# Moving the router's LayerNorm, transposes and logits into the attention's pipeline in a four-layer transformer kernel

## Chip, cores and metric

The kernel runs on one core of a Trainium2 chip. Its metric is the device time of one execution in microseconds (us).

## What is computed

Four layers, each `x = x + attention(layernorm(x))` and then `x = x + ffn(layernorm(x))`, on tokens of shape (4, 512, 256), fp32. Layers 0, 1 and 3 have a cross attention with 16 heads over 64 context keys, layer 2 a local attention over the same context. Each ffn is a mixture of 8 experts of which each token takes 2; the router in front of it is the part that the change touches:

```
def _layernorm(x, axis=-1, eps=1e-05):
    m = jnp.mean(x, axis=axis, keepdims=True)
    v = jnp.var(x, axis=axis, keepdims=True)
    return (x - m) / jnp.sqrt(v + eps)
...
        gate_logits = jnp.einsum('bnd,de->bne', x, gate_w)
        gate_probs = jax.nn.softmax(gate_logits, axis=-1)
        top_k_probs, top_k_idx = jax.lax.top_k(gate_probs, TOP_K)
```

Layers 1 and 2 add a bias to the logits. Layers 0, 2 and 3 then gather tokens by expert and run only the chosen experts; layer 1 runs all its experts on all tokens. Layer 3 limits how many tokens an expert takes.

## The kernel before

The 2048 tokens stay in SBUF as the tensor `x`, 16 tiles of 128 tokens. The program is a list of stages, and each stage gives one function for each of the five queues: `sync` (SyncE, direct DMAs), `gpsimd`, `scalar`, `vector`, `tensor`. The order of the instructions on an engine is the order in which they are written; between engines only semaphores hold. A signal is named `s_...`, `wait_ge` waits for it, `then_inc` raises it. For each layer the stages are attention, router, experts.

**Attention** (layers 0, 1, 3). It starts by loading four 256x256 weights and the biases (L439 to L445) and splitting them into high and low parts. Then `pipeline` runs the steps. A unit is two tiles, 256 tokens, so there are 8 units (`UNITS`). Step `s` (from -3 to 8; `s = 2 * i + k - 1`) works on several units at once: statistics and normalisation of unit s + 3 (L744 to L764, and `rstd` on GpSimd, L466), queries of s + 2 (L577), scores and softmax of s + 1 (L531, L719, L721, L651, L727, L729), the division by the sums on GpSimd (L486), transposes of the probabilities of s (L546), then for s - 1 the product with the values (L562, "PV" below), its split on ScalarE and VectorE (L661 and L692 on `headsT`), the output product (L602, L604) and the update of `x` (L787). The steps of i = 1 and 2 are in a hardware loop, the others are written out. One step takes one unit further. In the last two steps, 7 and 8, the pipeline runs empty: PV and output product of units 6 and 7 only.

**Router** (all layers). It waits for the attention's last update of `x`, loads `router_w`, and then runs its front, by four blocks of 512 tokens (four tiles): VectorE takes statistics (L956, L959, L961), GpSimd raises the variance to the power -1/2 (L878), VectorE normalises into `xn` (L969), TensorE transposes (L913), ScalarE copies the transposes out of PSUM into `route_xT` (L939), TensorE computes the logits, 128x8 a tile (L901, and L904 where there is a bias). TensorE's order is transposes of block i + 1, then logits of block i. VectorE copies all logits out of PSUM (L975), and from there on a chain of small VectorE instructions picks experts and places. Where tokens are gathered later, one DMA stores all of `xn` to DRAM (L870). `xn`, `route_xT` and the statistics lie in `arena`, the tensor that the attention's own tensors share.

**Layer 1's experts.** Their weights are loaded from the moment at which the attention's last update of `x` is done (L1841, L1842). ScalarE and VectorE split the first two of them beside the router (L1893, L1888, called from the router's `scalar` and `vector`), and the VectorE part stands ahead of the copy of the logits (L975).

## Time and profile before

| | |
|---|---|
| time, median of 3 runs | 1998.76 us (1993.4 to 1999.66) |
| the profiled execution's own time | 2001.38 us |
| its span, first to last instruction | 1999.6 us |
| TensorE busy (matmul) | 1582.7 us, 79% |
| VectorE busy | 1448.8 us, 72% |
| ScalarE busy | 873.4 us, 44% |
| GpSimd busy | 502.5 us, 25% |
| granted TensorE clock, mean | 0.873 of full |

Busy shares are of the whole span. Times within a trace are us from the start of the span. A clock of 1.00 is 2.4 GHz, one of 0.50 is 1.2 GHz. The four routers start at about us 170, 659, 1012 and 1521. The trace splits an fp32 matmul into several records, so counts of records are larger than counts of instructions in the program.

### The profile page before, as it was taken

How to read it: one execution, taken by the hardware profiler on the slowest of the kernel's cores; microseconds unless marked ns; L12 is line 12 of the kernel's file. 1: busy time of each engine (PE TensorE's matmuls, PEld its weight loads, DVE VectorE, ACT ScalarE, POOL GpSimd, SP SyncE). 2: the span in 40 equal slices, each digit the busy share in tenths (PEclk: the TensorE clock that was granted, in tenths of full speed). 3: DMA queues.
4: the chain of work that ended last, by engine and by line, in shares of the span. 5: the costliest groups of instructions: out<-in, count | busy, mean ns of one | idle time of the engine just before them, and what ended most of it. 6: DMA issues, size and time to landing. Idle time of an engine off the chain costs nothing.

```text
span 1999.6 us, 33308 instructions
## 1 busy us (share of the span) xinstructions
PE 1582.7 (79%) x10588; PEld 1466.3 (73%) x10588; DVE 1448.8 (72%) x2914; ACT 873.4 (44%) x1701; POOL 502.5 (25%) x596
## 2 busy tenths in 40 slices
PE   3887299997588788886772999994797289999993
PEld 3676299997477777775572999993686189999993
DVE  4874788885877466666437788876874679898985
ACT  2441266664244221222212676652442167676761
POOL 2421144442243000000001344431422113332320
PEclk8997599998799689997755999996997599999997
DMA  2001467773200200000013777743001356666754
GB/s 74 1 0 43 154 226 245 247 230 106 72 0 1 79 22 0 0 0 0 1 42 119 239 233 249 246 143 111 1 0 43 118 185 231 220 230 218 244 193 145
DMA packets 176547, 235.67 MB, mean 118 GB/s; under 512 B 18280, under 2 KB 120828, under 8 KB 176444
## 3 DMA queue, kind: packets, MB, share of 16 engines
q1 hardware_dynamic: 165212, 203.74, 31.9%
q0 software_dynamic: 11232, 30.69, 4.4%
q8 instruction: 49, 0.80, 0.2%
q14 instruction: 54, 0.44, 0.1%
HBM read 210.66 MB, written 23.72 MB: 117 GB/s over the span
## 4 chain that ended last, share of the span: by engine, by line
PE 55%; DVE 19%; issue 11%; ACT 5%; POOL 4%; DMA 3%; SPq 1%; DVEq 0%; POOLq 0%; ACTq 0%
PE psum L1399 11%; PE psum L1401 11%; PE psum L1400 11%; PE psum L1849 3%; PE psum L1850 3%; PE psum L1851 3%; PE psum L901 3%; POOL probs L486 3%; DVE x L1777 2%; PE psum L2059 2%; PE psum L562 2%; PE psum L913 1%; DVE w_parts L1641 1%; POOL kbd L493 1%; DVE h_parts L1665 1%
## 5 line engine op out<-in xcount | busy, mean ns | idle before, releaser
L1399 PE MATMUL psum<-xT_parts,w_parts 128*128 128x256 f32 x1024 | 300.4, 293 | 38.8 <-DVE xT_parts L1647 29.8
L1401 PE MATMUL psum<-xT_parts,w_parts 128*128 128x256 f32 x1024 | 297.0, 290 | 0.0
L1400 PE MATMUL psum<-xT_parts,w_parts 128*128 128x256 f32 x1024 | 297.0, 290 | 0.0
L1633 DVE TENSOR_TENSOR w_parts<-arena,w_parts 128x512 fp32r<-128x512 f32 x368 | 237.3, 687 | 67.3 <-ACT w_parts L1510 64.2
L1399 PE MATMUL psum<-w_parts,h_parts 128*128 128x256 f32 x936 | 272.3, 291 | 2.2 <-DVE w_parts L1641 2.2
L1401 PE MATMUL psum<-w_parts,h_parts 128*128 128x256 f32 x936 | 265.3, 283 | 0.0
L1400 PE MATMUL psum<-w_parts,h_parts 128*128 128x256 f32 x936 | 265.3, 283 | 0.0
L1510 ACT CAST w_parts<-arena 128x512 fp32r<-128x512 f32 x368 | 209.9, 623 | 113.2 <-DMA arena<-in_L_ffn_gate_w 38.7
L1399 PEld LDWEIGHTS psum<-xT_parts,w_parts 128*128 128x128 f32 x1024 | 204.4, 200 | 44.9 <-issue 20.5
L1400 PEld LDWEIGHTS psum<-xT_parts,w_parts 128*128 128x128 f32 x1024 | 204.4, 200 | 0.0
L1401 PEld LDWEIGHTS psum<-xT_parts,w_parts 128*128 128x128 f32 x1024 | 204.1, 199 | 0.0
L1641 DVE TENSOR_TENSOR w_parts<-arena,w_parts 128x512 fp32r<-128x512 f32 x276 | 178.2, 685 | 9.6 <-ACT w_parts L1521 9.1
L1399 PEld LDWEIGHTS psum<-w_parts,h_parts 128*128 128x128 f32 x936 | 179.8, 192 | 2.6 <-issue 2.4
L1521 ACT CAST w_parts<-arena 128x512 fp32r<-128x512 f32 x276 | 160.9, 632 | 44.2 <-PE psum L1401 40.9
L1400 PEld LDWEIGHTS psum<-w_parts,h_parts 128*128 128x128 f32 x936 | 180.2, 192 | 0.0
L1401 PEld LDWEIGHTS psum<-w_parts,h_parts 128*128 128x128 f32 x936 | 179.9, 192 | 0.0
L1383 POOL DMA_INDIRECT ys_scratch<-arena,rows_now x117 | 142.7, 1220 | 73.0 <-POOL rows_now L1379 53.3
L1665 DVE TENSOR_TENSOR h_parts<-arena,h_parts 128x512 fp32r<-128x512 f32 x220 | 150.0, 687 | 2.8
L1369 POOL DMA_INDIRECT arena<-xn_scratch,ids_now x117 | 131.1, 1121 | 72.5 <-POOL ids_now L1365 54.8
L486 POOL TENSOR_TENSOR probs<-probs,inverse 128x1024 f32<-128x1024 f32 x48 | 91.3, 1902 | 209.5 <-DVE inverse L729 209.5
L531 PE MATMUL psum<-kbd,qT 128*128 128x512 f32 (+1 forms) x288 | 98.3, 453 | 27.5 <-DVE probs L721 13.9
L1379 POOL COPY rows_now<-pair_rows 128x2 int32 (+3 forms) x69 | 25.3, 367 | 333.9 <-ACT arena L1588 232.8
(343 smaller groups left out, 3519.7 us busy)
## 6 DMA issues: line engine op xcount, KB each, us to landing
arena<-in_L_ffn_w SPq DMA_DIRECT2D x92, 512.0 KB, 4.8
arena<-in_L_ffn_W SPq DMA_DIRECT2D x92, 512.0 KB, 5.7
arena<-in_L_ffn_gate_w SPq DMA_DIRECT2D x46, 512.0 KB, 4.7
arena<-in_L_ffn_up_w SPq DMA_DIRECT2D x46, 512.0 KB, 5.8
arena<-in_L_ffn_down_w SPq DMA_DIRECT2D x46, 512.0 KB, 5.2
y_back<-ys_scratch SPq DMA_DIRECT2D x48, 256.0 KB, 3.8
xn_scratch<-arena SPq DMA_DIRECT2D x3, 2048.0 KB, 7.5
arena<-in_L_ffn_b SPq DMA_DIRECT2D x23, 128.0 KB, 3.7
```

The costliest lines, as they stand in the source:

```text
L486: g.tensor_tensor(p, p, inverse[n].unsqueeze(2).to_broadcast([P, HEADS, KEYS]), ALU.mult)\
L531: t.matmul(bank(c), qT[k % 2][za][:, c, n * P:(n + 1) * P], kbd[zb][:, c, bass.ds(b, 1), :].rearrange("p a n -> p (a n)"), start=(za, zb) ...
L1369: g.indirect_dma_start(out=x_rows[:, s.u, n, :], out_offset=None, in_=xn_rows, in_offset=bass.IndirectOffsetOnAxis(ap=ids_now[:, s.u, n:n ...
L1383: g.indirect_dma_start(out=ys, out_offset=bass.IndirectOffsetOnAxis(ap=rows_now[:, s.u, n:n + 1], axis=0), in_=y_rows[:, s.u, n, :], in_of ...
L1399: t_eng.matmul(o, ah, bh, start=first, stop=False)
L1400: t_eng.matmul(o, ah, bl, start=False, stop=False)
L1401: return t_eng.matmul(o, al, bh, start=False, stop=last)
L1510: a.copy(in_parts[m][s.u][0].rearrange("p c f -> p (c f)")[:, quarter(q)], raw_in[m][s.u][:, quarter(q)])\
L1521: a.copy(out_parts[s.u * lead][0].rearrange("p c o -> p (c o)")[:, q * 512:(q + 1) * 512], raw_out[s.u][:, q * 512:(q + 1) * 512]).then_in ...
L1633: ins = v.tensor_tensor(lo, raw_in[m][s.u][:, quarter(q)], hi.bitcast(FP32), ALU.subtract)
L1641: ins = v.tensor_tensor(lo, raw_out[s.u][:, part], hi.bitcast(FP32), ALU.subtract)
L1665: v.tensor_tensor(h_cols(s, 1, p), of, h_cols(s, 0, p).bitcast(FP32), ALU.subtract).then_inc(s_hsplit.sem, 1)
```

## The change

The router's front becomes a class, `RouterFront`, whose pieces the attention calls.

- In the attention of layers 0, 1 and 3, step s also takes the statistics of unit s - 2 after its update (VectorE, `statistics` and `variance`), GpSimd computes from them the factor and the shift (`inverse`, three instructions where there was one), and ScalarE normalises (`normalise`, Identity with scale and bias, where VectorE did it). Unit 7 comes after the last step.
- TensorE transposes blocks 0 and 1 in step 7 and block 2 in step 8, and computes the logits of blocks 0 and 1 in step 8 ahead of the output product of unit 7. Logits of block 2, transposes and logits of block 3 follow after the pipeline. ScalarE copies the transposes in between.
- `router_w` and the router's bias are loaded at the start of the attention's queue on SyncE. `xn` is stored by four DMAs, one a block.
- In layer 2, whose attention is another, the same pieces run in the router stage, one unit after the other: the statistics of unit u + 1 may be taken early, but `variance` of u + 1 waits until GpSimd has finished `inverse` of u.
- `xn`, `route_xT` and the statistics move out of `arena` to places beyond the attention's tensors. The hardware loop in `pipeline` is gone: all steps are written out.

```diff
+            shared.enter_context(nc.sbuf_tensor("under_token_rows", [P, ARENA + W_PARTS + H_TOKEN_ROWS], FP32))
+            token_rows = shared.enter_context(nc.sbuf_tensor("token_rows", [P, 64], FP32))
+            shared.enter_context(nc.sbuf_tensor("under_xn", [P, H_XN - H_TOKEN_ROWS - 64], FP32))
+            xn = shared.enter_context(nc.sbuf_tensor("xn", [P, TILES, D], FP32))
+            route_xT = shared.enter_context(nc.sbuf_tensor("route_xT", [P, 2, DC, 4 * P], FP32))
...
-                for i in (-1, 0):
-                    for k in range(2):
-                        step(i, k)
-                with eng.Fori(1, B - 1) as i:
-                    for k in range(2):
-                        step(i, k)
-                for i in (B - 1, B):
+                for i in range(-1, B + 1):
                     for k in range(2):
                         step(i, k)
...
                     wait_all(sp, x_before)
+                front.load(sp)
...
+                    if has(s - 2):
+                        front.inverse(g, s - 2)
...
+                    if s == UNITS - 1:
+                        t.wait_ge(*s_sub(TILES))
+                        front.transposes(t, 0)
                     if has(s):
                         transpose_probs(s, 0)
...
+                    if s == UNITS - 1:
+                        t.wait_ge(*s_q(UNITS))
+                        t.wait_ge(*s_xT(UNITS))
+                        front.transposes(t, 1)
+                    if s == UNITS:
+                        front.transposes(t, 2)
+                        t.wait_ge(*s_pT(2 * TILES))
+                        for b in range(2):
+                            front.logits(t, b)
...
                 pipeline(t, step)
+                front.logits(t, 2)
+                front.transposes(t, 3)
+                front.logits(t, 3)
...
+                    if s == UNITS - 1:
+                        front.copy(a, 0)
                     if has(s - 1):
                         u = s - 1
                         a.wait_ge(*s_pv(u + 1))
                         a.wait_ge(*s_y(u))
                         a.copy(flat(hT[0]), bank(4)).then_inc(s_hhi.sem, 1)
+                    if s == UNITS - 1:
+                        front.copy(a, 1)
...
+                    if has(s - 2):
+                        front.normalise(a, s - 2)
                     if has(s + 1):
                         exp(s + 1, 1)
 
                 pipeline(a, step)
+                front.copy(a, 2)
+                front.normalise(a, UNITS - 1)
+                front.copy(a, 3)
...
+                    if has(s - 2):
+                        v.wait_ge(*s_x(2 * (s - 2) + 2))
+                        front.statistics(v, ch, s - 2)
                     if has(s - 1):
                         v.wait_ge(*s_hhi(s))
                         low(flat(hT[1]), bank(4), flat(hT[0])).then_inc(s_hT.sem, 1)
...
+                    if has(s - 2):
+                        ch.wait()
+                        front.variance(v, ch, s - 2)
                     if has(s + 1):
                         shift(s, k, 0)
...
+            def statistics(self, v, ch, u):
+                for n in range(2):
+                    ch.add(v.bn_stats(token_stats[:, n, :], x[:, 2 * u + n, :]))
+
+            def variance(self, v, ch, u):
+                v.wait_ge(*self.s_shift(u))
+                v.memset(scrap[:, :], 0.0)
+                for n in range(2):
+                    ch.add(v.bn_aggr(token_moments[:, n, :], token_stats[:, n, :]))
+                ch.wait()
+                v.tensor_scalar(token_var[:, 2 * u:2 * u + 2], token_moments[:, :, 1], EPS, None, ALU.add).then_inc(self.s_var.sem, 1)
+
+            def inverse(self, g, u):
+                of = slice(2 * u, 2 * u + 2)
+                g.wait_ge(*self.s_var(u + 1))
+                g.tensor_scalar(token_shift[:, of], token_moments[:, :, 0], -1.0, None, ALU.mult).then_inc(self.s_rstd.sem, 1)
+                g.tensor_tensor(token_rstd[:, of], token_var[:, of], neg_half[:, 0:2], ALU.pow).then_inc(self.s_rstd.sem, 1)
+                g.wait_ge(*self.s_rstd(2 * u + 2))
+                g.tensor_tensor(token_shift[:, of], token_shift[:, of], token_rstd[:, of], ALU.mult).then_inc(self.s_shift.sem, 1)
+
+            def normalise(self, a, u):
+                a.wait_ge(*self.s_shift(u + 1))
+                for m in (2 * u, 2 * u + 1):
+                    a.activation(xn[:, m, :], x[:, m, :], ACT.Identity, bias=token_shift[:, m:m + 1], scale=token_rstd[:, m:m + 1])\
+                        .then_inc(self.s_norm.sem, 1)
...
+            def transposes(self, t, i):
+                if i >= 2:
+                    t.wait_ge(*self.s_xT(2 * i - 2))
+                t.wait_ge(*self.s_norm(TPB * i + TPB))
...
+            def copy(self, a, i):
+                a.wait_ge(*self.s_xT_ps(i + 1))
+                if i >= 2:
+                    a.wait_ge(*self.s_lg_ps(i - 1))
...
-                    sp.wait_ge(*s_norm(TILES))
-                    sp.dma_start(xn_rows.rearrange("(t p) d -> p t d", p=P), xn[:, :, :]).then_inc(s_xn_out.sem, 16)
+                    for i in range(B):
+                        sp.wait_ge(*front.s_norm(TPB * i + TPB))
+                        sp.dma_start(xn_rows.rearrange("(t p) d -> p t d", p=P)[:, TPB * i:TPB * i + TPB, :],
+                                     xn[:, TPB * i:TPB * i + TPB, :]).then_inc(s_xn_out.sem, 16)
```

Two places show the order. The first is TensorE at the end of the first attention, steps 7 and 8, (`probs` are the probabilities, `vbd` the values, `wo` the output weights). Before:

```order
L546 MATMUL psum<-ident,probs 128x128 x8
L562 MATMUL psum<-probsT,vbd 128x256 x8
L546 MATMUL psum<-ident,probs 128x128 x8
L602 MATMUL psum<-wo,headsT 128x256 x6
L604 MATMUL psum<-rows,ones_full 128x256
L602 MATMUL psum<-wo,headsT 128x256 x6
L604 MATMUL psum<-rows,ones_full 128x256
L562 MATMUL psum<-probsT,vbd 128x256 x8
L602 MATMUL psum<-wo,headsT 128x256 x6
```

The same stretch with the change (L553 is the old L546, L572 the old L562, L621 and L623 the old L602 and L604; L937 is the router's transposes, L955 its logits), from the transposes of block 0 to those of block 2 with the logits of blocks 0 and 1:

```order
L937 MATMUL psum<-ident,xn 128x128 x8
L553 MATMUL psum<-ident,probs 128x128 x8
L572 MATMUL psum<-probsT,vbd 128x256 x8
L937 MATMUL psum<-ident,xn 128x128 x8
L553 MATMUL psum<-ident,probs 128x128 x8
L621 MATMUL psum<-wo,headsT 128x256 x6
L623 MATMUL psum<-rows,ones_full 128x256
L621 MATMUL psum<-wo,headsT 128x256 x6
L623 MATMUL psum<-rows,ones_full 128x256
L572 MATMUL psum<-probsT,vbd 128x256 x8
L937 MATMUL psum<-ident,xn 128x128 x8
L955 MATMUL psum<-router_w,route_xT 128x8 x16
```

Three groups of transposes and two blocks of logits now stand between the last products of the attention; the output product of unit 7 comes behind them.

The second place is VectorE in a step of the pipeline in which all its parts have work, from the sums of one half to the first score maximum. Before:

```order
L727 TENSOR_REDUCE sums<-probs 128x16
L729 RECIPROCAL inverse<-sums 128x16
L744 ISA
L744 BN_STATS stats<-x 128x6
L744 ISA
L744 BN_STATS stats<-x 128x6
L746 REGISTER_ALU
L692 TENSOR_TENSOR headsT<-psum,headsT 128x512
L82 ISA
L752 MEMSET scrap 128x1
L754 BN_AGGR moments<-stats 128x2 x2
L82 REGISTER_ALU
```

With the change (`token_rows` holds the router's statistics):

```order
L758 TENSOR_REDUCE sums<-probs 128x16
L760 RECIPROCAL inverse<-sums 128x16
L775 BN_STATS stats<-x 128x6 x2
L907 BN_STATS token_rows<-x 128x6 x2
L723 TENSOR_TENSOR headsT<-psum,headsT 128x512
L786 MEMSET scrap 128x1
L788 BN_AGGR moments<-stats 128x2 x2
L790 TENSOR_SCALAR var_eps<-moments 128x2
L911 MEMSET scrap 128x1
L913 BN_AGGR token_rows<-token_rows 128x2 x2
L915 TENSOR_SCALAR token_rows<-token_rows 128x2
L750 TENSOR_REDUCE top<-psum 128x16
```

Two statistics come ahead of the split of `headsT`, and four small instructions ahead of the score maximum; the loop's register instructions are gone.

## Rows read from the trace of the kernel before

**Rows 1.** Chain of waits, us 100 to 235 (start, us, what), end of the first attention, router
```profile
165.50 0.60 ACT headsT L661
...
168.84 0.76 DVE x L787 x2
...
189.16 6.64 PE psum L901 x32
...
195.82 0.30 DVE arena L975
```

**Rows 2.** Windows (last three: granted clock, DMA share, GB/s), the first router's front
```profile
170.00:174.00 4.00, 0.00 (x0) 0.00 (x0) 3.86 (x20) 0.00 (x0) 1.35 (x2) 0.74 0.04 2
...
184.00:188.00 4.00, 4.00 (x21) 4.00 (x21) 0.00 (x0) 1.07 (x2) 0.00 (x0) 0.50 1.04 348
```

**Rows 3.** Timeline: transposes in the pipeline, output product; transposes and copies in the router
```profile
97.88 1.09 PE L546 MATMUL psum<-ident,probs 128*128 128x128 f32 x8 [1.04 <-POOL probs L486]
...
166.87 0.98 PE L602 MATMUL psum<-wo,headsT 128*128 128x256 f32 x6 [1.40 <-DVE headsT L692]
...
174.04 1.94 PE L913 MATMUL psum<-ident,arena 128*128 128x128 f32 x8 [5.23 <-DVE arena L969]
...
184.18 1.07 ACT L939 COPY arena<-psum 128x512 f32<-128x512 f32 x2 [3.94 <-PE psum L913]
```

**Rows 4.** Windows of the local attention, us 990 to 995
```profile
990.00:995.00 5.00, 1.08 (x8) 0.87 (x8) 3.14 (x8) 0.42 (x1) 0.00 (x0) 0.61 0.01 2
```

**Rows 5.** Timeline of one unit in the pipeline, us 101 to 113 (brackets: idle time, releaser)
```profile
101.41 0.74 DVE L744 BATCH_NORM_STATS2 stats<-x 128x6 f32 x2
...
103.08 0.69 DVE L692 TENSOR_TENSOR headsT<-psum,headsT 128x512 fp32r<-128x512 f32 x1 [0.94 <-ACT headsT L661]
...
104.23 0.69 POOL L466 TENSOR_TENSOR rstd<-var_eps,neg_half 128x2 f32<-128x2 f32 x1 [0.75 <-DVE var_eps L756]
...
104.32 1.23 DVE L719 TENSOR_REDUCE top<-psum 128x16 f32<-128x1024 f32 x1 [0.18 <-PE psum L534]
...
106.97 0.53 PEld L531 LDWEIGHTS psum<-kbd,qT 128*128 128x128 f32 x3 [0.38 <-DVE probs L721]
...
107.39 1.07 ACT L651 ACTIVATE probs<-probs 128x1024 f32<-128x1024 f32 x1
...
112.12 1.09 PE L546 MATMUL psum<-ident,probs 128*128 128x128 f32 x8 [0.92 <-POOL probs L486]
```

**Rows 6.** Timeline of layer 1's router, us 659 to 696: SyncE, ScalarE, VectorE
```profile
659.12 0.37 SPq L865 DMA_DIRECT2D router_w<-in_L_ffn_router_w  x1
...
659.54 0.33 SPq L867 DMA_DIRECT2D router_b<-in_L_ffn_router_b  x1
...
660.15 0.80 SPq L1841 DMA_DIRECT2D arena<-in_L_ffn_routed_w  x1
...
684.61 4.56 ACT L1893 CAST w_parts<-arena 128x2560 fp32r<-128x2560 f32 x2
...
686.98 5.56 DVE L1888 TENSOR_TENSOR w_parts<-arena,w_parts 128x2560 fp32r<-128x2560 f32 x2 [14.73 <-ACT w_parts L1893]
...
695.14 0.29 DVE L975 COPY arena<-psum 128x128 f32<-128x128 f32 x1 [2.60 <-PE psum L904]
```

**Rows 7.** Windows of layer 1's router, the end of the weights' transfer
```profile
671.00:672.00 1.00, 1.00 (x6) 0.97 (x5) 1.00 (x4) 0.00 (x0) 0.00 (x0) 0.50 0.21 52
```

**Rows 8.** Timeline of layer 3's router: first and last step of its front
```profile
1521.33 1.40 DVE L956 BATCH_NORM_STATS2 arena<-x 128x6 f32<-128x256 f32 x4
...
1547.52 0.29 DVE L975 COPY arena<-psum 128x128 f32<-128x128 f32 x1 [13.08 <-PE psum L901]
```

**Rows 9.** Timeline of layer 2's router: first statistics, first logits, first bias
```profile
1011.83 1.41 DVE L956 BATCH_NORM_STATS2 arena<-x 128x6 f32<-128x256 f32 x4
...
1021.12 0.86 PE L901 MATMUL psum<-router_w,arena 128*128 128x8 f32 x4
...
1021.91 0.59 PE L904 MATMUL psum<-router_b,ones_row 1*128 1x8 f32 x2
```

More of the change, by code:

```diff
@@ L801, in vector @@
                 v.wait_ge(*s_x(TILES))
+                ch = Chain(v, s_ch, chain_before(UNITS + 1))
+                front.statistics(v, ch, UNITS - 1)
+                ch.wait()
+                front.variance(v, ch, UNITS - 1)
             return Stage(sync, gpsimd, scalar, vector, tensor), [s_x(TILES)]
@@ L846, in build, with __init__, load, logits @@
         beside_router = {}
-        def router(L, weight, bias, x_before):
+        class RouterFront:
+            def __init__(self, L, weight, bias, pairs, logits_bank):
+                self.weight, self.bias, self.pairs, self.logits_bank = weight, bias, pairs, logits_bank
+                self.loads = 16 * (2 if bias is not None else 1)
+                self.s_w = signal("route_weights", self.loads)
+                self.s_var, self.s_shift, self.s_rstd = (signal(f"route_{k}", n * UNITS) for k, n in
+                                                         (("variance", 1), ("shift", 1), ("rstd", 2)))
+                self.s_norm = signal("route_normed", TILES)
+                self.s_xT_ps, self.s_xT = signal("route_xT_in_psum", B), signal("route_xT", 2 * B)
+                self.s_lg_ps = signal("route_logits_in_psum", B)
+            def load(self, sp):
+                sp.dma_start(router_w[:, :, :], self.weight.rearrange("(c p) e -> p c e", p=P)).then_inc(self.s_w.sem, 16)
+                if self.bias is not None:
+                    sp.dma_start(router_b[:, :], self.bias.rearrange("(o e) -> o e", o=1)).then_inc(self.s_w.sem, 16)
+            def statistics(self, v, ch, u):
[6 more added lines that the diff above has]
+                    ch.add(v.bn_aggr(token_moments[:, n, :], token_stats[:, n, :]))
+                ch.wait()
+                v.tensor_scalar(token_var[:, 2 * u:2 * u + 2], token_moments[:, :, 1], EPS, None, ALU.add).then_inc(self.s_var.sem, 1)
[15 more added lines that the diff above has]
+                t.wait_ge(*self.s_norm(TPB * i + TPB))
+                for j in range(TPB):
+                    for c in range(DC):
+                        ins = t.transpose(bank(self.pairs[i % 2][c])[:, j * P:(j + 1) * P],
+                                          xn[:, TPB * i + j, c * P:(c + 1) * P], ident[:, :])
+                ins.then_inc(self.s_xT_ps.sem, 1)
+            def copy(self, a, i):
+                a.wait_ge(*self.s_xT_ps(i + 1))
+                if i >= 2:
+                    a.wait_ge(*self.s_lg_ps(i - 1))
+                for c in range(DC):
+                    a.copy(route_xT[:, i % 2, c, :], bank(self.pairs[i % 2][c])).then_inc(self.s_xT.sem, 1)
+            def logits(self, t, i):
+                if i == 0:
+                    t.wait_ge(*self.s_w(self.loads))
+                t.wait_ge(*self.s_xT(2 * i + 2))
+                for j in range(TPB):
+                    o = bank(self.logits_bank)[:, (TPB * i + j) * E:(TPB * i + j + 1) * E]
+                    for c in range(DC):
+                        ins = t.matmul(o, route_xT[:, i % 2, c, j * P:(j + 1) * P], router_w[:, c, :], start=(c == 0),
+                                       stop=(c == DC - 1 and self.bias is None))
+                    if self.bias is not None:
+                        ins = t.matmul(o, ones_row[:, :], router_b[:, :], start=False, stop=True)
+                ins.then_inc(self.s_lg_ps.sem, 1)
@@ L849, in router @@
+        def router(L, front, x_before):
             nonlocal s_xn_out
-            s_xn_out = signal("tokens_stored", 16 if L != 1 else 0)
-            s_w = signal("route_weights", 16 * (2 if bias is not None else 1))
+            s_xn_out = signal("tokens_stored", 16 * B if L != 1 else 0)
             s_ch = signal(f"route_chain{L}", 0)
-            s_var, s_rstd, s_norm = signal("variance", B), signal("rstd", B), signal("route_normed", TILES)
-            s_xT_ps, s_xT = signal("route_xT_in_psum", B), signal("route_xT", 2 * B)
@@ L892, in tensor @@
             def tensor(t):
[L893 to L918 removed]
+                if L == 2:
+                    wait_all(t, x_before)
+                    for i in range(B):
+                        front.transposes(t, i)
+                        if i >= 1:
+                            front.logits(t, i - 1)
+                    front.logits(t, B - 1)
                 if L == 1:
@@ L933, in scalar @@
             def scalar(a):
-                for i in range(B):
-                    a.wait_ge(*s_xT_ps(i + 1))
-                    if i >= 2:
-                        a.wait_ge(*s_lg_ps(i - 1))
-                    for c in range(DC):
-                        a.copy(route_xT[:, i % 2, c, :], bank(2 * (i % 2) + c)).then_inc(s_xT.sem, 1)
+                if L == 2:
+                    for i in range(B):
+                        for u in (2 * i, 2 * i + 1):
+                            front.normalise(a, u)
+                        if i >= 1:
+                            front.copy(a, i - 1)
+                    front.copy(a, B - 1)
                 if L == 1:
@@ L2199, in build @@
         for L in range((stages + 1) // 2):
+            front = router_front(L)
             if L == 2:
```

112 lines of the change are left out of this document (37 added, 75 removed).

## The prediction

> **What bounds the kernel here.** I read the chain of waits first, around the end of the first attention. The last PV product ends at 165.5, the last update of `x` starts at 168.8, and the chain then runs through transposes and logits of the router until VectorE copies the logits at 195.8 [rows 1]. So the router's front lies bare on the path: 26.2 us from the end of the update (169.6) to the copy. Layer 3 repeats it, 1521.3 to 1547.5, again 26.2 us [rows 8]. Second, the windows, for the clock. TensorE's last dense work ends at 168.8; from 170 to 174 the granted clock averages 0.74, so it fell from 1.00 to 0.50 (2.4 to 1.2 GHz) at about 171.9, 3.1 us later, and between 184 and 188, with TensorE busy all the time, it is 0.50 [rows 2]. Eight transposes take 1.09 us in the pipeline and 1.94 us in the router [rows 3]. The front is thus done at half clock, which is half of what the change can win. Third, the timeline of one unit in the pipeline, for the room that the moved work finds there: a unit takes 14.2 us (97.88 to 112.12 between the same transposes [rows 3, 5]), and each engine shows its idle time and who ended it [rows 5].
>
> **In the pipeline, per unit (steps 2 to 6).** VectorE gets two more statistics, 0.74 us, and moments and variance, which for the old unit fill the time from the end of the split (103.77) to the score maximum (104.32) less its 0.18 of idle, some 0.4 us; I take 0.45 [rows 5]. The statistics come just where VectorE idled 0.94 us for ScalarE's part of `headsT`: covered, with 0.2 left. The 0.45 come in front of the score maximum, which had idled 0.18; the rest, 0.3, makes the shifted scores late by 0.3. TensorE waits for them (0.38 before its next scores), but it has 0.92 of idle ahead of the next transposes, where it waits for GpSimd; and ScalarE starts the exponential at 107.39 without idling, since it comes from copies, about 0.45 after the scores were ready [rows 5]. GpSimd gets three small instructions (the power, 0.69 us as for `rstd`, and two multiplications by or of two columns; with their waits I take 1.2 us) behind its `rstd` at 104.23, with nothing to do until the sums come at 110 [rows 5]. ScalarE gets two activations of 256 columns: two copies of 512 take 1.07 us [rows 3], so at most that, and I take 0.8; it idles there. In steps 5 and 6 the old statistics have already ended, so only steps 2 to 4 carry both. Cost between 0 and 0.45 a unit; I take 0.1 for nine steps, **0.9 us**, as every cover holds, though the thinnest by 0.2. If the covers were gone, the fourth rival is what comes. The loop's removal I cost at nothing: its register instructions lie under the waits above.
>
> **The end of layers 0 and 3.** From the end of the last PV at 165.5, us by us:
> In step 7 two groups of transposes come ahead of it, 2 x 1.09 at full clock [rows 3], less some 0.3 of TensorE's idle: 1.9. Behind it come the transposes of block 2 (1.0), two blocks of logits and the output product of unit 7 (166.87 to 168.8, 1.9). Two blocks of logits take 6.64 at half clock [rows 1]. They and the transposes are light work, and whether they hold the clock no row tells for sure. At full clock I take half, 3.3, and 6.3 in all; at half, 12.6. I set the fall at 4 us after the dense work ends: it came 3.1 after it where TensorE idled [rows 2], and light work can hold it longer but not make it come sooner. So 4 + 2 x 2.3 = 8.6. Then the update of `x` 0.8; statistics 0.74, moments and variance 0.6, GpSimd 1.2 (between 0.7 and 2.1, one to three powers), ScalarE 0.8, 3.4 with hand-offs [rows 1, 3, 5]; meanwhile TensorE does the logits of block 2, hidden. Transposes of block 3 at half clock 1.95, two copies 1.1 [rows 3], logits 3.4, hand-off 0.1. Sum 1.9 + 8.6 + 0.8 + 3.4 + 1.95 + 1.1 + 3.5 = 21.3, against 195.8 - 165.5 = 30.3. **Gain 9.0 in each of the two.** The chain behind it is unchanged. The stores of `xn` by blocks go out on SyncE as each block is normalised; what is queued behind them there, the experts' loads, waits for the routing anyway, and the last block is a quarter of the old store. In layer 3 GpSimd's tables wait for the last update of `x` in place of the store, with time to spare.
>
> **Layer 1.** With the bias a tile's logits take 0.86 + 0.59 at half clock, a block 5.8 [rows 9]. The last PV ended 4.1 before the update's end (659.1), at 655.0; now 656.9. Light work 1.0 + 2 x 2.9, output product 1.9: 8.8 at full clock, 4 + 2 x 4.8 = 13.6 with the fall. `x` is done at 671.3, twelve us later than before, and that moment starts the experts' weights. Before, they had landed by about 671.2, 11.1 after the first of their issues at 660.15 [rows 6, 7]; now 682.4, since router_w and its bias no longer stand ahead. ScalarE and VectorE then split them, 684.61 to 692.54, 7.9 us [rows 6], and VectorE copies the logits only after that: 690.4. The logits themselves are there at 685.2. So here the transfer becomes the bound. Against 695.1: **gain 4.8**.
>
> **Layer 2** runs the front bare, now by units. `variance` of one unit waits for GpSimd's three instructions on the unit before: 0.6 + 1.2 a round. The fourth unit's shift is there 8.1 us after `x`, normalised at 8.9; the transposes of block 1 (1.95) stand in front of the first logits, which start at 10.9 against 9.2 before [rows 9]. After that TensorE is the bound as before. **Loss 1.7** (0 to 4).
>
> **Starts.** router_w takes SyncE 0.42 us and router_w with bias 1.03 (659.12, 659.54, 660.15 [rows 6]) ahead of the attention's weights, which everything there waits for: 0.42 + 1.03 + 0.42 = **loss 1.9**. Between 0, if landing hides it, and 1.9.
>
> **Sum:** 9.0 + 9.0 + 4.8 - 0.9 - 1.7 - 1.9 = 18.3. The profiled execution took 2001.38, which gives 1983.1. Its time stands 2.6 above the median of 1998.76; against the median I say **1980.5**.
>
> **The rivals.**
> (1) The clock holds. The light work doesn't let it fall, also over the gap of 2.5 us before block 3. In layers 0 and 3: 1.9 + 6.3 + 0.8 + 3.4 + 1.05 + 1.1 + 1.8 = 16.4, gain 13.9 each; layer 1: `x` at 666.5, copy at 685.6, gain 9.6. Sum 37.4 - 4.5 = 32.9: 1966. For it: TensorE hardly idles. Against it: in the local attention the mean clock of 990 to 995 is 0.61, a fall at about 991.1 although TensorE still had small matmuls in that stretch, 1.08 us busy [rows 4], and in the router's front it never rose though TensorE was busy 4.00 of 4.00 us [rows 2]. The Trainium skill (TensorE: Matmul & The Clock Gate, Part 1, "What's actually happening") says that activity releases the throttle and that idling brings it back; by that rule alone, busy as TensorE is now, this rival would be the forecast. The two windows speak against reading "busy" so.
> (2) The clock falls as soon as PV ends. Then 12.6 in place of 8.6 (gain 5.0 each), and in layer 1 17.6 in place of 13.6 (gain 0.8): 10.8 - 4.5 = 6.3, 1992.
> (3) The move doesn't take place in layer 1: the weights' chain is later than I think, gain 0 there, 1985. This lies within the forecast's own range.
> (4) Slower: the ring closes over the new work. VectorE's 1.2 and GpSimd's 1.2 are not covered but stand in the ring score maximum, exponential, sums, GpSimd, transposes; 2.4 a unit in nine full steps and 1.2 in the six others is 29 us, so 18.3 + 0.9 - 29: 2008. It decides from about 1.2 us a unit. For it: the cover on VectorE is 0.2 us thin. Against it: each new piece has an idle stretch at its own place [rows 5].
>
> **How the numbers follow.** Forecast 0.52, own range 1974 to 1987; clock holds 0.22; clock falls at once, or another loss of that size, 0.17; ring closes, partly or wholly, 0.09, of which 0.05 end slower. A measurement of this kernel tells about 0.3% (6 us) from no change. Faster: the first two, most of the third and a little of the fourth, 0.87; same 0.08; slower 0.05. The range leaves out the far half of rival (1) and rival (4): 1967 to 1991.
>
> **What would show it.** The copy of the logits 21 us after the last PV in layers 0 and 3, with the clock at 0.50 before the output product of unit 7 ends; layer 1's weights issued some 12 us later than before and VectorE idle for them, not for the logits; layer 2's first logits 11 us after `x`; 14.2 to 14.4 us a unit in the pipeline. I am wrong if the clock stays at 1.00 through the logits, if a unit takes over 14.5 us, or if layer 1 waits for TensorE.

## The result and the profile after

The changed kernel took 1965.35 us (median of 4 runs, 1961.72 to 1968.83), against 1998.08 us for the kernel before in the same comparison: ratio 0.984, 95% interval 0.9815 to 0.9864. The forecast was 1980.5 with a range from 1967 to 1991. The sign was right; the gain was 32.7 us and not 18.3, and the median lies 1.6 us below the range.

| | before | after |
|---|---|---|
| median of the runs, us | 1998.08 | 1965.35 |
| profiled execution, us; span | 2001.38; 1999.6 | 1965.02; 1963.3 |
| mean granted clock | 0.873 | 0.883 |

The two profiled executions lie 36.3 us apart in span. The first question is where. I took the starts of VectorE's instructions that both kernels have (score maxima, logits' copy, first step of layer 3's search, whose line is L1145 before and L1221 after), and read off what lies between them:

| stretch, us | before | after | difference | forecast |
|---|---|---|---|---|
| start to layer 0's first score maximum | 47.5 | 49.1 | +1.6 | starts, +1.9 for all three layers |
| layer 0, first to last maximum | 104.5 | 103.6 | -0.8 | pipeline, +0.9 for all three |
| layer 0, last maximum to logits' copy | 43.8 | 34.3 | **-9.5** | -9.0 |
| copy to layer 1's first maximum | 337.7 | 339.8 | +2.0 | part of the starts |
| layer 1, first to last maximum | 108.0 | 108.7 | +0.7 | part of the pipeline |
| layer 1, last maximum to logits' copy | 53.6 | 47.6 | **-6.0** | -4.8 |
| copy of layer 1 to layer 3's first maximum | 699.6 | 700.4 | +0.8 | layer 2, +1.7 |
| layer 3, first to last maximum | 109.0 | 108.6 | -0.4 | part of the pipeline |
| layer 3, last maximum to logits' copy | 43.8 | 32.2 | **-11.6** | -9.0 |
| copy to the first step of the search | 97.3 | 93.7 | **-3.6** | 0 |
| first to last step of the search (18 steps) | 269.8 | 261.2 | **-8.6** | 0 |
| last step to the end | 85.0 | 84.2 | -0.8 | 0 |

Down to layer 3's logits' copy the profile gives 23.4 us, for which the forecast had 18.3. Another 13.0 lie in layer 3's experts, which the change doesn't touch and to which the prediction gave nothing.

**The tail of layer 0, as forecast.** The timeline of TensorE after the last PV product in the changed kernel (start us, us, what); it answers to [rows 1, 3]:

```profile
163.87 3.62 PE L572 MATMUL psum<-probsT,vbd 128*128 128x256 f32 x16
167.32 1.04 PE L937 MATMUL psum<-ident,xn 128*128 128x128 f32 x8
168.19 4.32 PE L955 MATMUL psum<-router_w,route_xT 128*128 128x8 f32 x32
172.37 1.63 PE L621 MATMUL psum<-wo,headsT 128*128 128x256 f32 x6
...
180.28 1.94 PE L937 MATMUL psum<-ident,xn 128*128 128x128 f32 x8 [1.36 <-ACT xn L928]
183.38 3.58 PE L955 MATMUL psum<-router_w,route_xT 128*128 128x8 f32 x16 [1.16 <-ACT route_xT L946]
```

The last PV product ends at 167.5; VectorE copies the logits at 187.0, 19.5 later. The forecast's 21.3 counts 1.9 ahead of the end of PV, so 19.4 of it lie behind. The part ahead came out at 1.3: from the last score maximum to the end of PV it takes 14.8 us, 13.5 before. 30.3 - 19.5 - 1.3 is the table's 9.5. The windows (start:end, length, busy time of PE, PEld, DVE, ACT, POOL; then granted clock, DMA share, GB/s) show the clock's fall in the middle of the two blocks of logits, between 170 and 172, 3 to 4 us after PV and ahead of the output product, which then runs at half clock (1.63, against 0.98 [rows 3]):

```profile
168.00:170.00 2.00, 2.00 (x21) 2.00 (x20) 1.03 (x5) 0.11 (x1) 0.71 (x2) 1.00 0.00 0
170.00:172.00 2.00, 2.00 (x16) 2.00 (x15) 0.00 (x0) 1.52 (x4) 0.36 (x2) 0.74 0.00 0
172.00:174.00 2.00, 2.00 (x10) 2.00 (x10) 0.00 (x0) 0.52 (x2) 0.00 (x0) 0.50 0.00 0
```

In layer 3 the same instructions run from 1503.10, and there the clock holds through both blocks and the output product:

```profile
1507.43 3.64 PE L955 MATMUL psum<-router_w,route_xT 128*128 128x8 f32 x32
1510.92 0.96 PE L621 MATMUL psum<-wo,headsT 128*128 128x256 f32 x6
...
1512.68 1.85 PE L955 MATMUL psum<-router_w,route_xT 128*128 128x8 f32 x16
1517.42 1.94 PE L937 MATMUL psum<-ident,xn 128*128 128x128 f32 x8 [2.90 <-ACT xn L928]
```

The window in which it falls:

```profile
1514.00:1516.00 2.00, 0.53 (x5) 0.43 (x4) 0.83 (x6) 0.00 (x0) 0.93 (x3) 0.95 0.01 4
```

A mean of 0.95 puts the fall at about 1515.8, 9.1 us after the end of PV, where TensorE waits for ScalarE. From PV's end to the copy it takes 17.4 us. That is rival (1) for the first half of layer 3's tail, and makes it 2.1 us shorter than layer 0's.

**Layer 1, as forecast by mechanism.** ScalarE waits for the experts' weights, and VectorE's copy stands behind the splitting; rows of the timeline, which answer to [rows 6]:

```profile
675.17 4.55 ACT L1969 CAST w_parts<-arena 128x2560 fp32r<-128x2560 f32 x2 [5.10 <-DMA arena<-in_L_ffn_shared_w]
...
677.53 5.56 DVE L1964 TENSOR_TENSOR w_parts<-arena,w_parts 128x2560 fp32r<-128x2560 f32 x2 [13.02 <-ACT w_parts L1969]
683.01 0.28 DVE L1051 COPY arena<-psum 128x128 f32<-128x128 f32 x1
```

The copy no longer waits for TensorE: it was 2.60 us of idle before, and there is none now.

**Layer 3's experts, not forecast.** The waits of VectorE, first of the kernel before, from the list of waits (us in total, times, longest):

```profile
DVE tries L1145 <- issue: 12.3, 2, 6.2
DVE tries L1145 <- DVE limit L1166: 2.6, 15, 0.2
```

and of the changed kernel:

```profile
DVE tries L1221 <- DVE limit L1242: 3.7, 17, 0.6
```

"issue" is idle time in which the engine waited for nothing that the profile shows. The timeline of the kernel before shows where one of the two lies, at the start of the second trip of the experts' hardware loop (`steps`, L129):

```profile
1736.45 0.17 DVE L1166 TENSOR_TENSOR limit<-limit,tries 128x8 int32<-128x8 int32 x1
1742.80 0.18 DVE L1145 TENSOR_TENSOR tries<-limit,arena 128x24 int32<-128x24 int32 x1 [6.19 <-issue]
```

and the changed kernel at the same place:

```profile
1709.47 0.17 DVE L1242 TENSOR_TENSOR limit<-limit,tries 128x8 int32<-128x8 int32 x1
1710.23 0.18 DVE L1221 TENSOR_TENSOR tries<-limit,arena 128x24 int32<-128x24 int32 x1 [0.59 <-DVE limit L1242]
```

TensorE, at full clock in both, pays for it. Windows of 20 us around the place (PE busy first), before and then after:

```profile
1727.50:1747.50 20.00, 17.00 (x133) 16.30 (x131) 13.41 (x26) 12.22 (x23) 6.75 (x8) 1.00 0.61 193
```

```profile
1706.90:1726.90 20.00, 19.80 (x167) 19.59 (x165) 17.82 (x34) 14.42 (x28) 8.15 (x9) 1.00 0.81 276
```

The DMA queues in the first of the two windows hold a line that the second lacks, three packets of instructions:

```profile
q14 instruction: 3, 0.02, 0.3%
```

So VectorE waited for its own code. The fetching goes on through the trip: from 1736.4 to 1832.4, one whole trip of the kernel before, the queue moves five packets, where the changed kernel shows none from 1709.4 to 1801.4, its trip of the same work:

```profile
q14 instruction: 5, 0.04, 0.1%
```

In the whole execution the kernel before has 54 packets on this queue and the changed one 46:

```profile
q14 instruction: 54, 0.44, 0.1%
```

```profile
q14 instruction: 46, 0.38, 0.1%
```

0.44 MB in 54 packets is 8 KB a packet: at 64 bytes an instruction (the Trainium skill, Vector Engine (DVE) Microarchitecture Reference, 1.2 Instruction fetch and dispatch) 128 instructions. Counted in the compiled program, VectorE's loop in layer 3 is 308 instructions long; it stands at 2125 to 2432 before, and at 2187 to 2494 with the change, since the written-out steps and the router's front add 62 instructions ahead of it. The experiments start there.

### The profile page after: what moved, and what is told of

Its sections match the earlier page's. It is cut to its first block, busy times and chain, and to the rows that moved or that the text cites. A ratio compares the mean times of both kernels' runs of the same rounds, so it can differ in the third digit from the quotient of the medians.

```text
span 1963.3 us, 32950 instructions
## 1 busy us (share of the span) xinstructions
PE 1557.6 (79%) x10588; PEld 1444.2 (74%) x10588; DVE 1429.8 (73%) x2898; ACT 904.9 (46%) x1765; POOL 515.1 (26%) x676
## 3 DMA queue, kind: packets, MB, share of 16 engines
q1 hardware_dynamic: 165356, 203.74, 32.5%
## 4 chain that ended last, share of the span: by engine, by line
PE 62%; DVE 18%; ACT 6%; issue 5%; POOL 4%; DMA 3%; SPq 1%; DVEq 0%; POOLq 0%; ACTq 0%
PE psum L1475 12%; PE psum L1477 12%; PE psum L1476 11%; PE psum L572 4%; PE psum L1925 3%; PE psum L1926 3%; PE psum L1927 3%; POOL probs L492 2%; PE psum L955 2%; PE psum L553 2%; DVE x L1853 2%; DVE sums L758 2%; PE psum L2135 2%; PE psum L538 1%; POOL kbd L500 1%
## 5 line engine op out<-in xcount | busy, mean ns | idle before, releaser
L1475 PEld LDWEIGHTS psum<-xT_parts,w_parts 128*128 128x128 f32 x1024 | 201.2, 197 | 39.4 <-issue 20.6
L1476 PEld LDWEIGHTS psum<-xT_parts,w_parts 128*128 128x128 f32 x1024 | 201.6, 197 | 0.0
L1477 PEld LDWEIGHTS psum<-xT_parts,w_parts 128*128 128x128 f32 x1024 | 201.3, 197 | 0.0
L538 PE MATMUL psum<-kbd,qT 128*128 128x512 f32 x288 | 97.6, 451 | 28.1 <-DVE probs L752 14.5
```

The costliest lines, as they stand in the source:

```text
L538: t.matmul(bank(c), qT[k % 2][za][:, c, n * P:(n + 1) * P], kbd[zb][:, c, bass.ds(b, 1), :].rearrange("p a n -> p (a n)"), start=(za, zb) ...
L1475: t_eng.matmul(o, ah, bh, start=first, stop=False)
L1476: t_eng.matmul(o, ah, bl, start=False, stop=False)
L1477: return t_eng.matmul(o, al, bh, start=False, stop=last)
```

## The experiments

### Where the code of a loop lies

Two theories. A: the two stretches of 6.2 us come from the place of the loop's code among its pieces of 128 instructions. B: they come from the move itself, or from how many hardware loops the program has.

**e1_unrolled**: the kernel before with the attention's loop written out, nothing moved.

```diff
-                for i in (-1, 0):
-                    for k in range(2):
-                        step(i, k)
-                with eng.Fori(1, B - 1) as i:
-                    for k in range(2):
-                        step(i, k)
-                for i in (B - 1, B):
+                for i in range(-1, B + 1):
                     for k in range(2):
                         step(i, k)
```

> The kernel before with the attention's hardware loop written out and nothing else. In the profile of the change VectorE's two idle stretches of 6.2 us at the start of the second and third trip of layer 3's experts' loop are gone, and with them 8.6 us of the 36.3 between the two profiles. Theory A: they are a matter of where the loop's code lies. Instruction code arrives in pieces of 8 KB (queue q14: 54 packets, 0.44 MB), which is 128 instructions of 64 bytes. VectorE's loop in layer 3 is 308 instructions: before, instructions 2125 to 2432, it touches 4 such pieces, in the change (2187 to 2494) 3. With the attention's loop alone written out it lies at 2171 to 2478, again 4 pieces, so A expects both stretches of 6.2 us to stay and the time within 3 us of 1998. Theory B: the number of hardware loops, or the attention's loop itself, is the cause; then they go, and the time is about 1989. The prediction costed the removal of the loop at nothing, which this tests as well: layer 0's logits copy at 195.8 within 0.5 us.

Measured: 1987.88 us (5 runs), ratio 0.9946 (0.9927 to 0.9965). The list of waits has no "issue" left at the search:

```profile
DVE tries L1139 <- DVE limit L1160: 3.7, 17, 0.6
```

The 18 steps of the search take 261.2 us as in the changed kernel. So the removal of the loop, alone, gains what the prediction costed at nothing, and A's expectation as I had put it missed: I had counted pieces from the program's first instruction. Either B holds, or the pieces begin elsewhere. Layer 0's copy came at 194.8 (195.8 before), outside the 0.5 us that I had named; 0.9 of that lies in the pipeline, which takes 103.6 us from first to last maximum, as in the changed kernel, and 104.5 to 105.1 in the profiles with the loop. In layers 1 and 3 no such difference stands out.

**e2_before_shift60** and **e3_after_shift66**: no move and no loop touched, only the code shifted, by 60 small instructions in the kernel before and 66 in the changed one. `masks` is a table that is not in use there.

```diff
                 ...
+                if L == 3:
+                    for n in range(60):
+                        v.memset(masks[:, 0, n // E, n % E:n % E + 1], 0.0)
                 v.wait_ge(*s_high(1))
```

> The kernel before with 60 small memsets on VectorE at the start of layer 3's attention, where it is idle for 5.9 us; they shift the code of layer 3's experts' loop from 2125 to 2185, so that it touches 3 pieces of 128 instructions and not 4. Theory A (place of the code): both stretches of 6.2 us go and the time falls by 8.6 us or a little less (the memsets may cost 0 to 2 us), to about 1990. Theory B (something of the move itself, or of the loops): both stay, 1998 to 2000.

> The changed kernel with 66 small memsets at the same place, which put the loop's first instruction at 2253, the same place within a piece (77 of 128) as in the kernel before: 4 pieces. Theory A: the two stretches of 6.2 us come back and the time rises by 8 to 10 us, to about 1974. Theory B: none comes back, 1965 to 1967.

Measured: e2 1988.76 us (7 runs), ratio 0.9949 (0.9932 to 0.9966); e3 1976.3 us (4 runs), ratio 0.9889 (0.9864 to 0.9914), 11.0 above the changed kernel. Waits of e2, then of e3:

```profile
DVE tries L1148 <- DVE limit L1169: 3.7, 17, 0.6
```

```profile
DVE tries L1224 <- issue: 11.7, 2, 6.0
```

Sixty memsets that compute nothing take the stretches away from the kernel before, and 66 bring them back to the changed one (search 261.2 and 269.5 us). B is out; A stands, with the first piece's place open. The search itself differs by 8.3 to 8.6 us in the profiles. The medians differ by 11.1 (e2), 11.0 (e3) and 12.0 (e1); where the other 2.5 to 3.5 us lie is not shown, and the stretches beside the search vary by that much between profiles.

**e8_before_shift20** and **e9_before_shift97**: the same edit with 20 and 97 memsets.

> The kernel before with 20 small memsets, not 60: the loop's code of 308 instructions begins 97 after a multiple of 128. Its pieces of 128 begin at an unknown place d within 128. So far: idle stretches of 6.2 us at start 77 (twice, 128 instructions apart), none at starts 9, 11 and 123, although counted from the program's first instruction 123 would touch four pieces. If four pieces make the stretches, they appear for exactly 51 of 128 starting places, a range that ends below 123 and holds 77; of the starts 97 and 46, which lie 51 apart, exactly one has them. This run tells of 97; the next of 46. Rival (some other rule than four pieces): both or neither.

> The kernel before with 97 small memsets: the loop's code begins 46 after a multiple of 128. The start 97 had both idle stretches (6.1 and 5.8 us). Theory (the stretches come when the 308 instructions touch four pieces of 128, which 51 of the 128 places do): 46 lies 51 before 97, so it has none, and the start of the second trip comes 5 us earlier against the first search than in the kernel before. Rival (some other rule): it has them too.

Measured: e8 has both stretches (search 269.5 us, 1998.64 us in one run), e9 none (261.2 us, 1985.62 us in one run). Waits of e8:

```profile
DVE tries L1148 <- issue: 11.9, 2, 6.1
```

Exactly one of two starts that lie 51 apart, as four pieces of 128 ask. In all: stretches at starts 77, 77 and 97 after a multiple of 128; none at 9, 11, 46 and 123. The pieces thus begin where 308 instructions from 123 still fit into three, and those from 77 don't. e7 below puts 128 more instructions ahead of the changed kernel's loop, so that it starts 11 after a multiple of 128 again: no stretch there either.

How the fetch works inside stays open. The Trainium skill (Advanced Engine Details and Errata, ISA Cache) states 32 KB for an engine other than TensorE, held as two lines of 16 KB, 256 instructions each. By two such lines, 308 instructions would be refetched at 51 of 256 starts, and 2125 and 2253 (before, and e3), which are 128 apart, could not both be among them; they are. The trace goes with pieces of 8 KB, of which this loop may touch three without being fetched anew; no other length was tried.

### The order of the light work and the clock

**e4_output_first**: the output product of the last unit ahead of the first two blocks' logits.

```diff
                     if s == UNITS:
                         front.transposes(t, 2)
-                        t.wait_ge(*s_pT(2 * TILES))
-                        for b in range(2):
-                            front.logits(t, b)
...
                 pipeline(t, step)
-                front.logits(t, 2)
+                for b in range(2):
+                    front.logits(t, b)
                 front.transposes(t, 3)
-                front.logits(t, 3)
+                for b in (2, 3):
+                    front.logits(t, b)
```

> The changed kernel with the first two batches' logits behind the output product of the last unit, not ahead of it. In layer 0 the 32 products of 8 columns run 4.32 us ahead of the last output product, which then runs at half clock (1.63 + 1.48 us). Theory: x is done 4.3 to 5.5 us earlier; statistics, GpSimd and normalising (4.5 us) pass under the logits, TensorE's idle 1.36 and 1.16 us around the last batch's transposes shrink, so the logits' copy comes 2.5 to 3 us earlier in layer 0, 3 to 4 in layer 3, and layer 1, whose weights' transfer starts from x, gains 4: about 1955. Rival (the clock falls that much earlier, since the products of 8 columns don't hold it, and the rest is bound by TensorE's own work at half clock): 0 to 3 us in all, 1962 to 1965.

Measured: 1953.7 us (4 runs, 1950.99 to 1956.57), ratio 0.9776 (0.9748 to 0.9804), 11.6 below the changed kernel. From the last score maximum to the copy it takes 31.3 in layer 0 (34.3 in the changed kernel), 31.3 in layer 3 (32.2), 39.8 in layer 1 (47.6). TensorE in layer 0:

```profile
170.02 0.98 PE L618 MATMUL psum<-wo,headsT 128*128 128x256 f32 x6 [0.53 <-DVE headsT L722]
...
171.80 3.64 PE L954 MATMUL psum<-router_w,route_xT 128*128 128x8 f32 x32
176.54 1.94 PE L936 MATMUL psum<-ident,xn 128*128 128x128 f32 x8 [1.11 <-ACT xn L927]
178.28 6.84 PE L954 MATMUL psum<-router_w,route_xT 128*128 128x8 f32 x32
```

Layer 0 gained 3.0, as expected, layer 3 only 0.9 where 3 to 4 were. Layer 1 gained 7.8 and not 4: with the bias its two blocks of logits run for 8.2 us ahead of the output product, and `x`, from which the weights' transfer starts, is done that much later in the changed kernel. The prediction had seen that `x` comes late there (its 12 us), and that this sets layer 1's end; this run shows what it costs. With `x` done earlier the copy there waits for TensorE again, by 1.19 us.

**e6_dense_filler** and **e10_one_filler**: the same kernel with dense products that nobody reads, in layers 0 and 3; four groups of four between the light work, and one group of five ahead of the last transposes.

```diff
                 for b in range(2):
                     front.logits(t, b)
+                for _ in range(5 if L != 1 else 0):
+                    t.matmul(bank(4), wp[3][0][:, 0, 0:P], hT[0].rearrange("p c n -> p (c n)"), start=True, stop=True)
                 front.transposes(t, 3)
```

> The kernel with the output product first, and in layers 0 and 3 four groups of four products of 512 columns (0.21 us each at full clock, 3.4 us in all) into a bank that nobody reads, between the light work behind the last output product: extra work, left without a use. It tests whether the clock falls because the products of 8 columns are light. Theory (they are): the granted clock stays at 1.00 up to the last logits in layers 0 and 3, the 64 products of 8 columns and the transposes take 8 us and not 11 to 15, so that the logits' copy comes 0 to 3 us earlier than in the kernel with the output product first, in spite of 3.4 us of added work. Rival (the clock falls for idle time or by its own time, whatever the products are): the clock falls as before and the copy comes 3.4 to 7 us later in each of the two layers.

> The kernel with the output product first, and in layers 0 and 3 five products of 512 columns without a use between the second batch's logits and the last transposes, where TensorE idles 1.1 us in layer 0. Four groups of four cost 1.2 and 1.0 us a layer and raised the clock again for 4 us. Theory: one group that lies in idle time raises or holds the clock for the transposes (1.94 to 1.0 us) and a part of the last 32 products of 8 columns (6.84 us at half clock), and the copy comes 1 to 3 us earlier a layer: about 1950. Rival (too little dense work to matter, or it delays the transposes): no gain or up to 1.5 us lost a layer, 1953 to 1957.

Measured: e6 1958.95 us (ratio 0.9807, 0.9785 to 0.9828), e10 1951.56 us (4 runs, 1947.2 to 1954.5; ratio 0.9754, 0.972 to 0.9788). Windows of e6 in layer 0:

```profile
174.00:176.00 2.00, 2.00 (x18) 2.00 (x17) 0.00 (x0) 1.27 (x3) 0.00 (x0) 0.90 0.00 0
176.00:178.00 2.00, 2.00 (x6) 1.51 (x7) 0.00 (x0) 0.00 (x0) 0.00 (x0) 0.50 0.77 262
178.00:180.00 2.00, 2.00 (x12) 1.85 (x11) 0.00 (x0) 0.61 (x2) 0.00 (x0) 0.75 0.00 0
180.00:182.00 2.00, 2.00 (x20) 1.96 (x18) 0.00 (x0) 0.46 (x1) 0.00 (x0) 1.00 0.00 0
182.00:184.00 2.00, 2.00 (x13) 2.00 (x12) 0.00 (x0) 0.00 (x0) 0.00 (x0) 0.60 0.00 0
```

With the filler the clock fell all the same, at about 175.6, and rose again once, at 179.0; in e4 TensorE, as busy, stays at 0.50 from 177 on. In e10 the last 32 products of 8 columns take 3.96 us in layer 0 and not 6.84, and the copy comes 28.8 us after the last maximum (31.3 in e4); in layer 3 it is 30.5 (31.3). The direction is clear in layer 0; between the two kernels' medians, 2.1 us apart with ranges that overlap, nothing is decided. Sixteen dense products cost more than they gave (32.5 and 32.3). Neither of my two expectations for e6, held throughout or not at all, was right.

That the filler brings the rise is likely but not proven. The clock rose again in all four tails with filler (layers 0 and 3 of e6 and e10) and in none of e4's three, where only light work stood behind the fall. But it also rose in four tails without filler, each time within 1 us of the end of the output product, which had run at half clock (layer 1 of the changed kernel and of e5, layer 0 of e5, layer 3 of e7), and in the changed kernel's layer 0 it did not rise there.

### The starts and the room in the pipeline

**e5_weights_first**: router_w and its bias loaded behind the attention's weights.

```diff
-                front.load(sp)
                 for n, k in enumerate("kvqo"):
...
+                front.load(sp)
                 if mixture:
```

> The changed kernel with the router's weights loaded behind the attention's weights and biases, not ahead of them. The prediction put 0.42 + 1.03 + 0.42 = 1.9 us on the three starts for this. Theory: layer 0's first score maximum comes at 47.5 as in the kernel before and not at 49.1, layers 1 and 3 gain some tenths each; about 1963.5. Rival (the start is bound by something else that the change moved, or the weights' arrival varies by more than that between runs): first maximum between 48.5 and 49.8, total unchanged.

Measured: 1966.2 us (ratio 0.9844, 0.9822 to 0.9866), first maximum at 48.8. Inconclusive: the kernels with the old start have it between 47.2 and 48.7, those with the changed one between 48.4 and 49.9, and 48.8 fits both. The term of 1.9 is not settled; its effect on the total is below what can be measured.

**e7_stats_three_times**: VectorE takes the new statistics three times (1.5 us a unit more, of no use).

```diff
-                for n in range(2):
-                    ch.add(v.bn_stats(token_stats[:, n, :], x[:, 2 * u + n, :]))
+                for again in range(3):
+                    for n in range(2):
+                        if again:
+                            v.bn_stats(masks[:, again - 1, 0, 0:6] if n else masks[:, again - 1, 1, 0:6], x[:, 2 * u + n, :])
+                        else:
+                            ch.add(v.bn_stats(token_stats[:, n, :], x[:, 2 * u + n, :]))
```

> The changed kernel with the new statistics of each unit taken three times by VectorE (two of the three into a table that is not in use): 1.5 us a unit more on VectorE. It measures how near the pipeline is to the case in which its ring of waits closes over VectorE's new work, which the prediction put at 1.2 us a unit more. Theory (the ring has that much room): units stay at 14.2 to 14.6 us, layer 0 from first to last score maximum at most 3 us longer than 103.6, total up by 0 to 8 us, a part of it the tail's 1.5 us in each layer. Rival (the pipeline's period follows VectorE at once): 1.5 us x 7 units x 3 layers = 31 us more, about 1997.

Measured: 1973.97 us (ratio 0.9881, 0.9859 to 0.9903), 8.6 more than the changed kernel. From first to last maximum the three attentions take 0.9, 0.8 and 0.9 us longer, where some 10 us of VectorE's time were added to each; the rest is paid in the tails of layers 1 and 3 (1.7 and 2.5) and in layer 2, which takes its statistics bare (2.7 from `x` to the copy). In layer 0 a unit takes 14.55 us and not 14.2. So of 1.5 us more a unit at most 0.4 shows: the ring of waits holds most of 2.7 us a unit on VectorE (the change's 1.2 and these 1.5), where the prediction let it decide from about 1.2. More work on GpSimd, the other half of rival (4), was not tried.

## Why the prediction was wrong

**The step that failed: "The loop's removal I cost at nothing: its register instructions lie under the waits above."** The sentence prices what the removed instructions took to run. It leaves out that adding and removing instructions moves the code behind them. The kernel before stood on a bad place: three packets of code on each return of layer 3's loop, 6.2 us of idle VectorE twice, 8.6 us of span in the two profiles and 11.0 in the medians of the changed kernel and e3. The changed one doesn't, and e2, e3, e8 and e9 show that the place alone does it; e1, that writing out the loop would have been enough. It is no merit of the move. The row "DVE tries L1145 <- issue: 12.3" stood in the waits of the kernel before, and I had read the waits around the change only.

With the code put back to the bad place (e3) the change measures 1976.3, 22.2 us below the kernel before by its ratio (0.9889 of 1999.86, the median of the kernel before in that comparison), and inside the range. Of the rest:

- **Ends of layers 0 and 3, 9.0 each.** Layer 0's mechanism and size are right: 9.5, with the clock's fall 3.5 us after PV, which I had set at 4. That it fell so near is partly luck: in the four profiles with this order (changed kernel, e3, e5, e7) it falls 3.2 to 9.8 us after PV in layer 0 and 3.6 to 9.1 in layer 3. Layer 3 gained 11.6, since the clock held until 1515.8 there. Kernels with the same order show 34.3, 34.5 and 33.5 us for layer 0's tail (changed kernel, e3, e5) and 32.2, 32.7 and 34.2 for layer 3's; the kernels before all have 43.8. The six average a gain of 10.2, between 9.3 and 11.6; the term was 9.0.
- **Layer 1, 4.8.** 6.0. The transfer became the bound as forecast. Against the last score maximum `x` was done 10.2 us later (27.8 us behind it, 17.6 before) and not 12, since the clock fell later than I had set (5.4 us after PV); the transfer and the splitting follow from there.
- **Layer 2, loss 1.7.** 1.7: from `x` to the logits' copy it takes 36.0 us in the five profiles with the old front and 37.7 in the six with the new one and its statistics taken once. The first logits start 10.9 after `x`, as forecast. The stretch from layer 1's copy to `x` came out 0.9 shorter, which is why the table shows only 0.8.
- **Starts 1.9 and pipeline 0.9.** 1.6 at layer 0, not settled by e5; 2.0 on the way to layer 1's first maximum, a stretch that takes between 337.7 and 341.5 in the twelve profiles; -0.5 for the pipeline in all three attentions. Units come every 14.2 us, in the forecast's 14.2 to 14.4.
- **Copy to the search in layer 3, 3.6 in the profiles.** Not the change's: this stretch takes between 93.5 and 98.7 us in the twelve profiles of this study, with the same instructions, and the kernel before shows both 97.3 and, with shifted code, 93.6. The five profiles with the old front average 94.9, the seven with the new one 95.7. In the windows of the kernel before the clock is 0.56, 0.50 and 0.80 from 1612 to 1621, in the changed one 1.00 at that place. Every comparison of two single profiles of this kernel carries such a spread.

Rival (1) was given 0.22 and 1966 us, and the median came to 1965.35, but not by its mechanism: in layers 0 and 1 the clock fell, and between a quarter and a third of the gain (8.6 of 36.3 us in the profiles, 11.0 of 32.7 in the medians) came from the code's place. A forecast must not be read as confirmed by a total.

The Trainium skill (TensorE: Matmul & The Clock Gate, Part 1, "What's actually happening") has activity release the throttle. The trace agrees in part: in layer 0 TensorE is busy 2.00 of 2.00 us in each window from 168 to 174 while its clock falls from 1.00 to 0.50, and in e6, with dense products mixed in, it rises again.

## What to carry to other kernels

An idle stretch with the releaser "issue" at the first instruction of a hardware loop's trip can be a fetch of code, as here: look for packets on the instruction queue in that window, compare the loop's length and place with the pieces that the instruction queue moves, and before costing any edit at nothing ask what it shifts. When a change is measured, put the code of long loops at a comparable place in both kernels, or its luck is booked as the change's. And where light work and a dense product stand in front of the same wait, put the dense one first: here it ran while the clock was still up, and what waits for it (`x`, the statistics and a transfer of weights) started that much sooner: e4 gained 11.6 us by order alone. e10 has the lowest median here, not told apart from e4.

## What was unexpected of the hardware

- VectorE idles 5.7 to 6.2 us on each return of a loop of 308 instructions in three of the eight programs that differ in its place, and not at all in the other five; nothing else in the profile names the cause than packets on the instruction queue (54 against 45 in the same program with 60 instructions more).
- 60 instructions of VectorE that do nothing made a kernel faster by 11 us, 97 of them by 14 us (one run), and 20 of them did not.
- With the same instructions in the same program, the clock fell 3.5 us after the last PV product in layer 0, with TensorE busy throughout, and 9.1 us after it in layer 3, behind the output product.
- Behind five dense products of 512 columns, 1.91 us, the 32 light ones took 3.96 us in layer 0 and not 6.84 (one profile of each kernel).
